# A block loop of sixteen slots per turn, written out as straight code on every engine

**Trace summary.** The page is one execution under the profiler, slowest core; times in us unless marked ns, Lnnn a source line. Parts: engine busy times, 40 slices in busy tenths (PEclk is TensorE's granted clock), DMA queues, the critical chain, the costliest instruction groups (busy, mean ns, idle before and its releaser), DMA issues.

```text
span 747.5 us, 12930 instructions
## 1 busy us (share of the span) xinstructions
PE 678.9 (91%) x2955; PEld 397.0 (53%) x2955; DVE 609.0 (81%) x1007; ACT 491.2 (66%) x852; POOL 345.1 (46%) x289
## 2 busy tenths in 40 slices
PE   6987889789998899999999899998999997799991
PEld 5875668577877534444444344443444433566661
DVE  5899789999974678888887788886888887888886
ACT  6445667455665687777777577775777773588881
POOL 1655768296997123223223223222223225029994
PEclk9999999999999999999999999999999999899996
DMA  9958997477776023444444344444444445839994
GB/s 374 370 128 223 241 220 199 114 187 189 201 205 190 2 66 104 130 138 147 140 130 144 114 134 148 134 135 124 131 130 150 129 142 168 330 121 357 419 378 195
DMA packets 77230, 136.08 MB, mean 182 GB/s; under 512 B 14832, under 2 KB 49200, under 8 KB 75904
## 3 DMA queue, kind: packets, MB, share of 16 engines
q1 hardware_dynamic: 69152, 121.26, 49.1%
q0 software_dynamic: 6880, 10.01, 6.2%
q10 hardware_dynamic: 1152, 4.33, 2.2%
HBM read 92.08 MB, written 33.80 MB: 168 GB/s over the span
## 4 chain that ended last, share of the span: by engine, by line
PE 74%; DVE 11%; DMA 8%; issue 4%; ACT 2%; POOL 1%; DVEq 0%; SPq 0%; ACTq 0%; POOLq 0%
PE bank_h L1340 15%; PE bank_oy L1372 15%; PE bank_h L1423 10%; PE bank_h L1287 9%; PE bank_tw L1365 8%; DMA arena<-in_taps 6%; PE bank_h L1289 4%; DVE arena L850 4%; PE bank_oy L1261 4%; PE bank_oy L1330 4%; PE bank_tw L1322 4%; DMA arena<-field 1%; DVE arena L360 1%; DVE arena L1030 1%; DMA field<-in_xa 1%
## 5 line engine op out<-in xcount | busy, mean ns | idle before, releaser
L617 POOL TENSOR_TENSOR arena<-t_var,half 128x8 f32<-128x8 f32 x64 | 105.6, 1650 | 268.2 <-DVE t_var L1046 268.2
L1287 PE MATMUL bank_h<-field,arena 128*128 (+1 forms) x512 | 138.2, 393 | 22.6 <-DMA arena<-in_taps 11.0
L752 ACT ACTIVATE arena<-bank_h,b_all 128x1024 f32<-128x1024 f32 x128 | 136.4, 1130 | 0.0
L1340 PE MATMUL bank_h<-y_t,w_c 64*128 64x512 f32 x512 | 128.3, 620 | 0.6 <-ACT arena L752 0.6
L1372 PE MATMUL bank_oy<-arena,w_s 128*64 128x512 f32 x512 | 124.0, 605 | 0.6 <-DVE arena L1110 0.6
L1287 PEld LDWEIGHTS bank_h<-field,arena 128*128 128x128 f32 x512 | 96.2, 194 | 48.0 <-issue 31.3
L680 ACT ACTIVATE field<-bank_h,dwb 128x256 f32<-128x256 f32 (+1 forms) x128 | 60.6, 474 | 73.1 <-PE bank_h L1289 72.9
L386 POOL DMA_DIRECT2D arena<-field x128 | 78.7, 620 | 48.2 <-PE bank_h L1289 40.1
L1182 DVE SCALAR_TENSOR_TENSOR bank_h<-field,bn,bank_h 128x256 f32<-128x256 f32 (+1 forms) x188 | 76.3, 459 | 13.8 <-PE bank_h L1423 13.1
L360 POOL TENSOR_TENSOR arena<-arena,field 128x1024 f32<-128x1024 f32 x30 | 69.5, 2347 | 26.4 <-ACT field L807 26.4
L1110 DVE SCALAR_TENSOR_TENSOR arena<-bank_oy,cols,arena 128x512 f32<-128x512 f32 x64 | 48.0, 750 | 41.2 <-PE bank_oy L1372 40.8
(11 more groups left out here) (143 smaller groups left out, 1003.4 us busy)
## 6 DMA issues: line engine op xcount, KB each, us to landing
arena<-in_taps SPq DMA_DIRECT2D x128, 192.0 KB, 3.2
arena<-in_x_blocks SPq DMA_DIRECT2D x64, 256.0 KB, 2.6
t_dram<-arena SPq DMA_DIRECT2D x64, 256.0 KB, 2.9
arena<-t_dram SPq DMA_DIRECT2D x32, 512.0 KB, 6.2
out<-arena SPq DMA_DIRECT2D x32, 512.0 KB, 5.1
arena<-r_dram SPq DMA_DIRECT2D x120, 128.0 KB, 2.9
arena<-field POOLq DMA_DIRECT2D x128, 73.5 KB, 3.4
field<-in_xa SPq DMA_DIRECT2D x8, 1056.0 KB, 12.1
```

The costliest lines, as they stand in the source:

```text
L617: pool.tensor_tensor(r, t_var[:, (k - 5) % 4, :].rearrange("p (t g) -> p t g", g=2), half[:].rearrange("p (t g) -> p t g", g=2), ALU.pow). ...
L752: nc.scalar.activation(hidden[:, kk % 2, q, :], bank_h[q][:], ACT.Gelu_apprx_tanh, bias=b1_all[:, q:q + 1]).then_inc(gelu_done, 1)
L1287: pe.matmul(conv_out[j], tap_ring[:, j, shift * P:(shift + 1) * P], strips[:, m, c, :, :, shift:shift + R_OUT], start=(shift == 0), stop=F ...
L1340: last = pe.matmul(bank_h[q][:, g * BLOCK:(g + 1) * BLOCK], w1_c[gp, q * P:(q + 1) * P], y_t[gp, kk, :], start=True, stop=True)
```

**Old kernel.**

| | before |
|---|---|
| device time, median of 3 runs | 748.82 us (748.77 to 749.78) |
| time of the profiled execution | 749.64 us |
| span of the profiled execution | 747.5 us |
| instructions counted in the span | 12930 |
| PE busy | 678.9 us (91%) |
| DVE busy | 609.0 us (81%) |
| ACT busy | 491.2 us (66%) |
| POOL busy | 345.1 us (46%) |
| mean granted TensorE clock | 0.976 |
| instruction queues q14 and q8 | 33 and 13 packets, 0.27 and 0.21 MB |

**Task.**

```python
x = x + conv_block(_ln_c(x))      # 7x7 depthwise conv, layer norm over 64 channels, 64->256->64 with gelu, times ls
t = _to_tokens(x)                 # (4, 64, 256, 64) -> (4, 16384, 64)
t = t + ffn(_ln_t(t))             # W, batch norm over all tokens, then
                                  # yt = sigmoid(wx_t + yt @ V.T) along the 16384 tokens
x = _from_tokens(t, x)
```

**Change tried.**

`slots` no longer holds a loop. The same `blocks(u, k)` is emitted for each of the 67 slots with `u` and `k` both the constant slot number, on PE, DVE, ACT, POOL and the DMA-issuing queue SP. The two names of the loop's bounds go.

```diff
         LAST = BLOCKS + 3
         DIRECT = BLOCKS - 4
-        LOOP_FROM, LOOP_TO = UNROLL, BLOCKS
...
         def slots(eng, body):
 
-            for u in range(LOOP_FROM):
-                body(u, u)
-            with rolled(eng, LOOP_FROM, LOOP_TO, UNROLL) as i:
-                for k in range(UNROLL):
-                    body(i + k, k)
-            for u in range(LOOP_TO, LAST):
+            for u in range(LAST):
                 body(u, u)
```

**Effect.** Run time went down by 1.3%.

| | before | after |
|---|---|---|
| device time, median of 4 runs each | 749.3 us (748.77 to 751.91) | 741.18 us (738.61 to 742.77) |
| time of the profiled execution | 749.64 us | 741.58 us |
| span of the profiled execution | 747.5 us | 739.8 us |

The ratio of the times is 0.9868, with a 95% interval from 0.9823 to 0.9913. So the kernel is faster. The medians differ by 749.3 - 741.18 = 8.1 us and the profiled spans by 7.7 us. Applied to the 748.82 us measured first, the ratio gives 738.9 us, with 735.6 to 742.3 us for its interval. The ratio isn't the quotient of the two medians in the table, which is 0.9892 and would give 740.7 us.

The account below looks back on a forecast made before the run. The prediction took TensorE to bound the block stage and removed the loss at the loop's two returns, 3.66 + 0.24 + 3.18 + 0.24 = 7.3 us: 748.82 - 7.3 = 741.5 us, range 739.8 to 744.5 us.

Parts of the forecast that it names:

- TensorE bounds the stage, a slot takes 5.72 us, and straight code costs nothing.: Block stage: TensorE works without a gap at full clock, 5.72 us from one `up` to the next, also in straight code.
- The strongest way to a slower kernel: Straight slots: VectorE stands 3.28 us at three or four places, time ends at 749 to 752 us; chance of slower 0.05.
- VectorE's stall alone makes the loss, and the loss lies on TensorE's path.: Loop's two returns: TensorE needs VectorE's product and falls behind, its slots 3.66 and 3.18 us too long.
- The wait is for its own instructions.: First return of the loop: VectorE stands 3.28 us on "issue", waiting for no semaphore, only for its own instructions.
- The sum of 7.3 us for the slots.: Slots of both returns and those behind them: 3.66 + 0.24 + 3.18 + 0.24 = 7.3 us removed by straight code.
- The code behind the slots also moves ... about a microsecond, which sets the range: Code after the slots moves in memory; its own loops could win or lose about a microsecond, giving 739.8 to 744.5 us.

**Why the prediction was right in its cause and too narrow in its range.**

The main cause of the gain: at each of its two returns VectorE had to fetch the top of its loop's code again and stood still for 3.28 and 3.16 us. TensorE waited for VectorE's product, 2.24 and 2.11 us, and then ran for a while at a lower granted clock (0.56 in the window 424.22:427.50, behind the first pause). The slots of the two returns and those behind them were 7.68 us too long together, 4.35 us of it by the pauses and 3.33 us by the clock. With straight code these slots take 5.71 or 5.72 us like their neighbours. The block stage, from TensorE's first `up` to the matmul that opens the batch norm's total, went from 386.90 to 379.49 us.

**TensorE bounds the stage, a slot takes 5.72 us, and straight code costs nothing.** Right. In the new kernel all 67 slots are straight, and none shows a pause for code: in the window 350:600 PE is busy for all 250.00 us, at a granted clock of 1.00. The strongest way to a slower kernel was that VectorE would stand as long at several places of straight code. It didn't happen: VectorE waits on "issue" nowhere between 345 and 600 us. Three times as much code for these slots was not what was fetched either: from 326 to 610 us of before, the span of the loop's three turns, the instruction queues moved 0.20 MB (q14 0.15, q8 0.05), and from 328 to 605 us of after 0.27 MB (0.11 and 0.16).

**VectorE's stall alone makes the loss, and the loss lies on TensorE's path.** Right, and shown by runs. With straight code on VectorE alone and loops on the other four engines, the block stage took 379.39 us. With the loop on VectorE alone it took 385.38 us, with slots of 7.97 and 9.63 us. That is 5.9 us of the 7.4. The pauses were as long as before, and the 1.5 us that are missing come from the clock, which was granted higher on balance (1.00 and 0.82 in the two long slots against 0.85 and 0.88 before, 1.00 in the slots behind them against 0.95 and 0.90).

**The wait is for its own instructions.** Right. With a loop of eight slots on VectorE, 182 instruction records long, three returns were taken, and the block stage took 379.21 us. With the loop of before left in place and the hint on VectorE, the wait was gone, too (379.19 us), and so were the two packets on instruction queue q14 that lie around each return of before. A turn of 343 records on VectorE stalled and one of 182 didn't, while ScalarE's turns of 249 and SyncE's of 217 cost nothing either, and TensorE took its turns of 550 records and 416 matmuls at no cost: with the loop on all but VectorE the block stage took 379.39 us. Whether the number of records alone decides isn't shown. Where the turn's code lies may matter as well, or instructions that the trace doesn't record; no run here tells them apart.

**The sum of 7.3 us for the slots.** Nearly right: the block stage gave 7.4 us. One term was too small. The prediction took 0.24 us for the slot behind the second return, as behind the first, and that slot was 0.60 us too long (6.32 us), at a granted clock of 0.90. The rows of both returns had to be read, not one.

**"The code behind the slots also moves ... about a microsecond, which sets the range", 739.8 to 744.5 us.** This step failed. The prediction let the code behind the slots add about a microsecond either way, its author's estimate that no row or run gave, and put the stage ahead of the blocks at nothing. In the two profiles the code behind the slots gave 2.1 us: 0.8 us in the recurrence and 1.3 us in the tail behind VectorE's last operation. With the 7.4 us of the block stage that is 9.5 us, and 748.82 - 9.5 = 739.3 us lies below the range already. The stage ahead took 1.8 us the other way. The ratio of 0.9868 puts the kernel at 738.9 us on the scale of the first measurement, also below the range. The miss is small against the scatter: the interval of that figure, 735.6 to 742.3 us, holds the forecast of 741.5 us. That the new median of 741.18 us lies so near to it is partly luck, as the kernel before had gone up to a median of 749.3 us by then.

- The stage ahead of the blocks doesn't repeat to a microsecond. Its end lay between 250.23 and 256.14 us in six traces of six kernels, though its code is the same in all. The three kernels with the loop on TensorE, ScalarE, GpSimd and SyncE ended it at 250.23 to 252.44 us, the three with straight code on these at 254.25 to 256.14 us. With one trace of each, a link can't be told from scatter. But scatter there is: runs of the new kernel lay between 738.61 and 742.77 us. Three runs of the kernel before that agreed within 1 us made it look steadier than it is: later it took up to 751.91 us, and 749.2 to 760.39 us beside the experiments. A range of some 4 us to either side would have been in keeping with that, by an estimate from these spreads.
- The code behind the slots mattered more than allowed for, and in one direction. The recurrence is 0.8 us shorter, and that goes with VectorE's long loop (103.36 to 103.54 us in the three traces that have it, 102.60 to 102.95 us in the others); no run shows why. From VectorE's last operation to the end of the span it took 4.78 us before and 3.46 us after. In the trace TensorE's last branch, the one over the code for the rare second attempt, lasts 3.36 us before (L1443) and 0.36 us after (L1437). Part of it is hidden behind other work, so 1.3 us came off. All three traces in which TensorE, with ScalarE, GpSimd and SyncE, has straight slots show the short tail (3.42 to 3.46 us), and all three in which it has the loop show the long one (4.78 to 5.24 us). Whether VectorE has its loop makes no difference to the tail. TensorE's last branch goes with it: it took 3.36, 3.88 and 3.70 us in the three traces with TensorE's loop (before, loop on all but DVE, before with a hint) and 0.36 us in the three without. Why it is long there was not tried by itself and isn't shown.

**What to carry to other kernels.**

Look behind a loop's closing branch for idle time on "issue" on the engine that the others wait for: here it was the loop's price, 3.28 and 3.16 us at the two returns, and a slot-to-slot difference on the bounding engine gives its size, with the slot behind it counted too. What cost here was code that had to be fetched again, and not the branch: a turn of 343 records stalled VectorE and one of 182 didn't. Unrolling everything, a body of eight slots and a hint for the one engine that stalled all removed it here, with block stages of 379.49, 379.21 and 379.19 us. Unrolling on that engine alone did, too (379.39 us), so do it there alone if code size matters.

Before giving a range, ask how well the untouched stages repeat, and not only how exact the changed one is.

**What the runs showed of the hardware.**

- Behind pauses of PE of 2.24 and 2.11 us the granted clock was low for a while (0.85 and 0.88 in the slot, 0.95 and 0.90 in the next): the rest of the slot took 1.42 and 1.07 us too long and the next slot 0.24 and 0.60 us. With the loop on VectorE alone the pauses were as long (2.19 and 2.21 us), yet the first cost nothing beyond itself (granted clock 1.00), and the second 1.70 us in its own slot (0.82) and nothing in the next (1.00). So the price behind a pause was not the same in these runs.
- One hinting instruction at the top of each turn reduced VectorE's stall at the first return from 3.28 to 0.03 us, and the packets on instruction queue q14 between 425 and 610 us, a stretch with the second return in it, from 8 to none.
- TensorE's jump over skipped code at the end of the program took 3.36 us before and 0.36 us after, with no edit to it.
